# Batch norm blocks among the aggregation's copies, and a product whose first four tiles take their last block in a second pass

**Profiler page.** One profiled execution on the slowest core, in us unless ns is written; L12 is line 12 of the kernel. 1 busy time (PEld: TensorE's weight loads), 2 busy tenths in 40 slices (PEclk: granted clock), 3 DMA queues, 4 the chain that ended last, 5 costly groups with the idle time before them and its releaser, 6 DMA issues.

```text
span 4936.1 us, 336038 instructions
## 1 busy us (share of the span) xinstructions
PE 4848.5 (98%) x131770; PEld 4189.5 (85%) x131771; DVE 2896.4 (59%) x16568; ACT 1965.2 (40%) x15397; POOL 841.9 (17%) x5073
## 2 busy tenths in 40 slices
PE   8999999999999999999999999999999999999989
PEld 7865599999999999999999999999999445555554
DVE  8733366666666666666666666666666614544551
ACT  0111055555555555555555555555554002122110
POOL 0000022222222222222222222222222000000000
PEclk9999999999999999999999999999999999999989
DMA  2022200000000000000000000000000100011111
GB/s 71 24 75 85 88 5 0 0 0 0 0 0 0 0 0 0 0 0 0 0 0 0 0 0 0 0 0 0 0 0 18 42 17 20 18 37 37 37 41 39
DMA packets 33945, 81.07 MB, mean 16 GB/s; under 512 B 1609, under 2 KB 8099, under 8 KB 33873
## 3 DMA queue, kind: packets, MB, share of 16 engines
q1 hardware_dynamic: 33873, 80.03, 4.5%
HBM read 58.08 MB, written 21.95 MB: 16 GB/s over the span
## 4 chain that ended last, share of the span: by engine, by line
PE 92%; DVE 4%; issue 2%; DVEq 1%; ACT 0%; POOL 0%; POOLq 0%; ACTq 0%
PE psum L507 65%; PE psum L579 8%; PE psum L370 5%; PE psum L591 4%; PE psum L358 4%; PE psum L488 2%; PE psum L565 2%; PE psum L655 2%; DVE r L926 1%; DVE r L921 1%; DVE r L919 1%; PE psum L431 0%; PE psum L470 0%; DVEq L921 0%; DVEq L913 0%
## 5 line engine op out<-in xcount | busy, mean ns | idle before, releaser
L507 PE MATMUL psum<-h,r 128*128 128x16 f16 (+1 forms) x80000 | 3005.5, 181 | 8.7 <-ACT psum L745 4.5
L507 PEld LDWEIGHTS psum<-h,r 128*128 128x128 f16 x80000 | 2637.8, 96 | 9.5 <-DVEq L1045 5.2
L507 PE MATMUL psum<-h,hn 128*128 128x16 f16 (+1 forms) x40000 | 2124.2, 177 | 0.0
L507 PEld LDWEIGHTS psum<-h,hn 128*128 128x128 f16 x40000 | 1592.4, 96 | 0.0
L1051 DVE TENSOR_TENSOR_SCAN psum<-mul_rz,psum 128x6 f32<-128x6 f32 x5000 | 853.9, 171 | 534.5 <-PE psum L507 485.4
L745 ACT COPY psum<-big 128x2 f32 (+1 forms) x7506 | 1002.9, 163 | 0.0
L320 POOL TENSOR_TENSOR upd_add<-upd,signs 128x4 f32<-128x4 f32 x2500 | 499.3, 200 | 2535.0 <-DVE upd L1070 1775.7
L758 ACT ACTIVATE mul_n<-psum 128x2 f32<-128x2 f32 x2500 | 433.3, 173 | 1120.0 <-DVE psum L1051 1120.0
L1070 DVE TENSOR_TENSOR_SCAN upd<-upd_mul,upd_add 128x8 f32<-128x8 f32 x2500 | 417.2, 167 | 301.1 <-ACT upd_mul L763 301.1
L767 ACT ACTIVATE upd_add<-psum 128x2 f32<-128x2 f32 x2500 | 433.1, 173 | 297.4 <-DVE psum L1057 297.4
L1066 DVE TENSOR_TENSOR_SCAN h<-upd_mul,upd_add 128x8 f16<-128x8 f32 x2500 | 424.7, 170 | 169.6 <-POOL upd_add L320 4.5
(11 more groups left out here) (232 smaller groups left out, 2578.0 us busy)
## 6 DMA issues: line engine op xcount, KB each, us to landing
ws<-in_Wl SPq DMA_DIRECT2D x9, 1024.0 KB, 5.4
ws<-in_Wr SPq DMA_DIRECT2D x9, 1024.0 KB, 7.6
edge_counts<-adj SPq DMA_DIRECT2D x5, 1220.7 KB
edge_weights<-big SPq DMA_DIRECT2D x1, 6103.5 KB
adj_rows<-big SPq DMA_DIRECT2D x1, 6103.5 KB
adj<-adj_rows SPq DMA_DIRECT2D x1, 6103.5 KB
big<-edge_counts SPq DMA_DIRECT2D x1, 6103.5 KB
adj<-edge_weights SPq DMA_DIRECT2D x1, 6103.5 KB
```

Source lines behind the costliest of these rows:

```text
L507: m = mm(places, whh16[g][:, part, 2 * kc + k, (2 * c + j) * P:(2 * c + j + 1) * P], state.unsqueeze(1).broadcast_to([P, COPIES, 2 - part] ...
```

**Old kernel.**

- runs of before, us: 4938.89, 4949.38, 4949.66 (median 4949.38)
- profiled execution, us: 4938.18
- its span, us: 4936.1
- mean granted TensorE clock: 0.992 of full speed
- PE (TensorE matmul) busy: 4848.5 us, 98%
- PEld (weight load) busy: 4189.5 us, 85%
- DVE (VectorE) busy: 2896.4 us, 59%
- ACT (ScalarE) busy: 1965.2 us, 40%
- POOL (GpSimd) busy: 841.9 us, 17%
- chain that ended last: PE 92%, DVE 4%, issue 2%, ACT 0%
- waits of PE from 3972 us on, longest lines: L381 for VectorE 18.4 us in 11; L579 for VectorE 8.3 us in 4; L358 for ScalarE (L785) 5.9 us in 1

**Computes.**

```python
def _L1_gnn_ref(x, W1, b1, gamma, beta, W2, b2, edge_index):
    ...
    w = dinv[src] * dinv[dst]
    def agg(h):
        return jax.ops.segment_sum(w[:, None] * h[dst], src, num_segments=n)
    h = x @ W1 + b1
    h = agg(h)
    mu = jnp.mean(h, axis=0)
    var = jnp.var(h, axis=0)
    h = gamma * (h - mu) * jax.lax.rsqrt(var + BN_EPS) + beta
    h = jax.nn.relu(h)
    h = h @ W2 + b2
    h = agg(h)
    return h
x = _layernorm(x + _L1_gnn_ref(...), axis=-1)
```

**Modification.** ScalarE copies the 12 aggregation results as before, but normalises block 0 behind copy 7, block 1 behind copy 9, and blocks 2 and 3 behind the last. TensorE no longer waits for all four blocks: tiles 0 to 3 of `l1h2` first take blocks 0 to 2 each, in their four banks, waiting for a block only in tile 0, and then block 3 in a second pass; tiles 4 to 9 run as before.

```diff
-            def rows_product(name, bank0, cols, w, base=0, before=None):
+            def rows_product(name, bank0, cols, w, base=0, before=None, t0=0):
 
-                for t in range(NT):
+                for t in range(t0, NT):
...
             agg_cols("l1agg", 0, hn, adj_v)
-            pe.wait_ge(s("l1norm"), KT)
             pe.wait_ge(s("l1w2_in"), 16)
-            rows_product("l1h2", 4, r1, wslot(1))
+            for k0, k1 in ((0, KT - 1), (KT - 1, KT)):
+                for t in range(4):
+                    for k in range(k0, k1):
+                        if t == 0:
+                            pe.wait_ge(s("l1norm"), k + 1)
+                        m = mm(psum[0:NP, 4 + t], r1[:, k, t * NP:(t + 1) * NP], wslot(1)[:, k], start=(k == 0), stop=(k == KT - 1))
+                    if k1 == KT:
+                        m.then_inc(s("l1h2_done"), 1)
+            rows_product("l1h2", 4, r1, wslot(1), t0=4)
...
             take_turned("fc", 0)
-            take_cols("l1agg", 0, r1, None)
-            for f in range(KT):
+            def norm(f):
+
                 act.wait_ge(s("bn_ready"), f + 1)
                 nc.scalar.activation(r1[:, f], r1[:, f], ACT.Relu, scale=bnc[:, 0, f:f + 1], bias=bnc[:, 1, f:f + 1]).then_inc(s("l1norm"), 1)
 
+            for i in range(12):
+                f, (n0, n1) = i // 3, NCH[i % 3]
+                act.wait_ge(s("l1agg_done"), i + 1)
+                nc.scalar.copy(r1[:, f, n0:n1], psum[:, i % 4, 0:n1 - n0]).then_inc(s("l1agg_stored"), 1)
+                if i in (7, 9):
+                    norm((i - 7) // 2)
+            norm(2)
+            norm(3)
             take_turned("l1out", 4, r1)
```

**Estimate beforehand.** The prediction took TensorE to set the time around the change, short of work only once. Wait 5.9 - 0.2 plus clock 2.9 gave 8.6 us less: 4949.4 - 8.6 = 4940.8 us, range 4928 to 4945.

**After the run.** Run time stayed within half a per cent, down by 0.21%.

| | before | changed |
|---|---|---|
| median, us (11 runs each) | 4947.78 | 4934.44 |
| lowest to highest, us | 4938.12 to 4949.66 | 4931.44 to 4938.88 |
| ratio of the changed to before | | 0.9979, 95% interval 0.9970 to 0.9988 |
| profiled execution, us (span) | 4938.18 (4936.1) | 4938.86 (4936.7) |

The ratio goes by the means and is 10.4 us less, with an interval of 5.9 to 14.8 us. The medians differ by 13.3 us: seven of the eleven runs of before lie at 4947 to 4950 us and four near 4938 us. Yet the two profiled executions are equal: one is among the fastest of before, the other among the slowest of the changed kernel. So the spans cannot be compared as wholes; the traces have to be compared stage by stage.

A forecast was written before the change was run, and what follows sets the result against it.

The forecast's parts named there:

- TensorE's wait of 5.9 us would shrink to 0.2 us: Between last aggregation chunk and next product: TensorE starts tile 0 at once on blocks 0 and 1, waiting only for block 2.
- the low clock came from the wait and would go with it, 2.9 us: Start of the product behind the wait: seven matmuls at clock 0.52 took 5.74 us instead of 3.0; 2.7 to 3.0 lost.
- all that follows shifts whole: Everything behind the product hangs on it, so it should move earlier by the full 8.6 us, 4949.4 to 4940.8.
- strongest way to not faster: Later stage: the clock takes its low stretch there; with 10.8 us scatter the median could be 4951 us; within 0.3%: 0.64.
- the level to start from: Whole kernel: runs of before stand near 4939 and 4949.5 us; with the saving 4930 or 4941; forecast 4940.8 from 4949.4.
- the sum: Around the product's start: 5.9 us wait removed, 0.2 us wait left, 2.9 us low clock removed, 8.6 us less.

**Why the prediction was right, and what it missed.**

The main cause of the measured outcome: TensorE no longer waits 5.9 us for the batch norm, and it no longer runs the start of the next product at the lower clock level, which that wait brought on. From the end of the last aggregation chunk to the end of the product it took 43.17 us before and takes 34.80 us now, 8.4 us less. Of this 5.7 us are waiting and 2.7 us the clock. A second trace of each order gave 43.3 and 34.8 us. The whole kernel took 4934.4 us instead of 4947.8.

- **That TensorE's wait of 5.9 us would shrink to 0.2 us: held.** The traces show 5.86 and 0.20 us. Two normalisations of 1.43 us fit between ScalarE's copies, and TensorE never had to wait for a PSUM bank during the aggregation.
- **That the low clock came from the wait and would go with it, 2.9 us: held, a little too large.** With the old order kept and the wait filled with matmuls that nobody uses, the product started as late as before and took 34.61 us instead of 37.31. That is 2.7 us. With the change the granted clock is 1.00 where it was 0.52. The price is not the same in each execution: in a trace of the old order with the same wait of 5.9 us, in which only the experts' waits were filled, the product took 36.2 us, 1.5 us above full clock. The Trainium skill, "TensorE: Matmul & The Clock Gate", "Part 1: The HAM clock gate", says that the default state is throttled and activity releases it; the product behind the filled wait, 34.61 us instead of 37.31, agrees.
- **What each half brings alone was left unsaid by the prediction, and is the more instructive part.** ScalarE's new order alone shortened the stretch by 1.8 us, because the last block's statistics begin only after the last copy and TensorE still waited for that block, 4.5 us, and ran at a clock of 0.54 behind it. TensorE's two passes alone took 5.7 us off: the idleness broke into 2.0 us and shorter pieces, and the clock stayed up in the one execution that was traced. Both together: 8.4 us.
- **That all that follows shifts whole: held for the work, not for the clock.** The experts of the third layer began 6.9 us earlier in the profiled execution and still ended at the same time, since behind each of their four waits of 2.1 us the clock was low in this execution (granted 0.79 over 8 us, 1.7 us lost each) and not in that of before. The waits themselves had not changed. This is what the prediction named as its strongest way to not faster, the clock taking its low stretch in a later stage, put at 4951 us (4940.8 + 10.8 is 4951.6). It came in the traced execution, at 4938.86 us, but it did not decide the median.
- **The step that failed was the level to start from.** The prediction took the two levels of before, near 4939 and 4949.5 us, less 8.6 us, as the two levels of the changed kernel, 4930 or 4941 us, and named the upper, 4940.8. Eleven runs lie between 4931.4 and 4938.9 us instead, in no two levels, with a median of 4934.4. The time was 6.4 us below the 4940.8 predicted. It was within the range, but the range of 17 us spans both levels, and the medians differ by 13.3 us and not by 8.6. What bears out the sum is the stretch of 8.4 us in the traces, not the time of the whole.

What makes the levels was tested by filling these four waits, in both kernels, with eight matmuls each that nobody uses. The kernel before, whose 55 runs lay below 4940 us in 12 cases and mostly at 4946 to 4950 us, then ran at 4938.5 to 4941.5 us, 0.9988 of itself. So its upper level hangs on these short waits. That it is the clock behind them is read from other traces, where the low clock behind all four cost 6.8 us of the 9.3 us between the means of the two levels. Between the filled kernels the change is worth 9.0 us of the medians, close to the 8.4 us of the traces, and the 10.4 us of the plain ratio (interval 5.9 to 14.8) agree with it too.

The plain medians differ by 4.4 us more than those of the filled kernels: filling took 7.8 us off the kernel before and only 4.2 us off the changed one. In these runs the changed kernel thus lost less to the experts' waits. Whether that belongs to the change or to chance is not shown.

Two things stay open. No trace caught the kernel before at its upper level. And nothing here shows why its runs fall into two levels and those of the changed kernel into none. The Trainium skill, "TensorE: Matmul & The Clock Gate", "Part 1: The HAM clock gate", says of the monitor's window that it is free-running and "doesn't reset when your kernel starts", so that the same kernel measures differently from run to run. The scatter fits with it, but no run here shows the mechanism.

**What to carry to other kernels.**

A wait of TensorE can cost more than its length: read the granted clock behind it and add what the slow start loses, here 2.7 us on a wait of 5.9, and on waits of 2.1 us either 1.7 us or nothing. If a product waits for the last of several inputs, order its sum so that the late input comes in a second pass over as many tiles as there are free banks, and let the producer finish the early inputs meanwhile; each half alone brought less, 1.8 and 5.7 us of the 8.4. When a gain is smaller than the scatter, compare stages between traces, from one event to the next, and not spans or medians.

**What the runs showed of the hardware.**

- A TensorE wait of 2.1 us was followed by a low clock in some executions and not in others, with the same instructions around it: granted clock 1.00 over the 8 us around all four of the experts' waits in one trace, 0.79 around each in another; with ScalarE's new order alone it was 0.79 around two of the four. Waits of 5.9 and 4.5 us before the batch norm's product were followed by it in each trace that had them unfilled; the price varied: the product took 37.3, 37.4, 36.9 and 36.2 us, against 34.6 at full clock.
- Eight unused matmuls per expert, 32 in the kernel of 336,038 instructions, made it 0.12% faster (0.9988, interval 0.9979 to 0.9997) and drew its runs together from a spread of 10.5 us to one of 3.0 us.
- The scatter can be located in the traces: the stretch of the experts took 592.4 to 592.5 us in two traces of before, 599.6 us in that of the changed kernel, and 599.4 us both with TensorE's two passes alone and with the wait before the product filled. The GRU, 65% of the chain, took 3193.2 to 3194.5 us from its first matmul to its last in all eight traces.
